# Pairwise attention pooling on one core: the first half head of a unit in two column parts, with chunk 0 of z between them

## The chip, the cores and the metric

One core of a Trainium2 chip. The metric is the device time of one execution in microseconds (us). PE is TensorE's matmul stream and PEld its weight loads; DVE is VectorE, ACT ScalarE, POOL GpSimd, SP SyncE with its DMA queue.

## The reference

For each of 2048 batches x is a 39 x 64 matrix. All 741 pairs of its rows are multiplied element by element, each product goes through a hidden layer with relu, and a head gives a logit for the pair. The softmax over the 741 logits weights the products, and their sum goes through a last column.

```python
row, col = np.triu_indices(F, k=1)
ip = x[:, row, :] * x[:, col, :]                              # 2048 x 741 x 64
hidden = relu(einsum('bpd,da->bpa', ip, W_w) + b_w)
logits = einsum('bpa,a->bp', hidden, W_h) + b_h[0]
a = softmax(logits, axis=1)[:, :, None]
y = sum(a * ip, axis=1) @ W_p + b_p
```

## The kernel before, in words

**Layout.** The batches stand in two halves of 1024, one on partitions 0 to 63 and one on 64 to 127 (D = 64 features). A *step* handles 4 batches of each half; there are 256 steps. Two steps are a *unit* (128 units), 16 steps are a *group* (16 groups). The pairs are laid out as 39 fields times 19 offsets, 741 per batch (PAIRS).

**The work of a step.** DVE multiplies the rows of x into `prod` (line 260, one instruction a step, four buffers). PE turns `prod` into `z` in three chunks, k = 0, 1, 2 (`hidden_layer`, line 417): 8 matmul calls of 64 rows x 32 columns of the array and 494 moving columns each. All is fp32, and each such call stands in the trace as two matmuls with a weight load each. `z` has two buffers, and chunk after chunk they alternate. ACT applies bias and relu to a chunk and writes `hidden` (`rectify`, line 344). When all three chunks of a step are in `hidden`, PE computes its logits in two halves of 8 calls with 371 or 370 columns (`first_half`, `second_half`, `logit_half`, line 449). They add into `logits`, two banks of PSUM that gather a whole group: POOL writes `head_w` per step so that only that step's rows of the result are other than zero (line 221). The two halves write the same banks from different row tiles, so `second_half` waits on `half_done` for the first to be complete.

**The work of a unit.** `cross_work` (line 410) transposes the rows of x for a coming unit (line 393) and forms gram matrices (line 404), from which the weighted sum is later taken without the products. DVE copies both out (lines 245, 246, 267); SP loads x, writes the gram matrices to DRAM and reads the needed bands back once a group.

**The end of a group.** DVE takes the maximum of the logits (line 273) and a bias from it (line 276). ACT computes the exponentials with their sum (line 352). In ACT's order this stands behind the relu of chunk 1 of the new group's second step (line 360). Only then does `logits_free` rise, PE may go on (wait in line 507), and `open_logits` starts the banks anew with 8 tiny calls of 2 columns (line 439). DVE then sums exponentials times values (line 282).

**PE's order** is written out by hand in `unit_work` (line 467). For a unit that begins with step s it is: first half of s, z(s+2, 1), second half of s, z(s+2, 2), first half of s+1, z(s+3, 0), second half of s+1, z(s+3, 1), cross work, z(s+3, 2), and, if `following`, z(s+4, 0), where z(a, k) is chunk k of step a. `body` is two such units; the loops of lines 505 and 509 run it, and the wait of line 507 and the opening of the logits stand ahead of each group's first body. The last group's loop (line 514) and three more units (lines 517 to 519) follow, then the last two steps' halves.

**Waits on PE.** `hidden_layer` waits for the step's products if k is 0 (line 421) and for the relu two chunks back, which frees the z buffer (line 423); line 424 is the instruction in which that wait stands in the trace. `first_half` waits for `head_w` and for the step's three relus (lines 457 to 459); `second_half` for `half_done` (line 463). On ACT, the relu of chunk 0 waits for the second half four steps back (line 342). On DVE, a product waits until chunk 2 of the step four before has been computed (line 259).

Of the kernel before, what the change touches and what calls it, by code (L numbers as in the profile page):

```python
# [5 lines left out]
def bass_pairwise_attention_pooling(  # L6
# [26 lines left out]
    A = w_hidden.shape[1]  # L33
# [4 lines left out]
    PAIRS = FIELDS * OFFSETS  # L38
# [15 lines left out]
    TILE = 32  # L54
# [3 lines left out]
    HCOLS = (PAIRS + 1) // 2  # L58
    THIRDS = 3
# [14 lines left out]
    with ctx:  # L74
        def sb(name, shape, dt=fp32):
            return ctx.enter_context(nc.sbuf_tensor(name, shape, dt))

        def ps(name, shape):
            return ctx.enter_context(nc.psum_tensor(name, shape, fp32))

        def sem(name):
            return ctx.enter_context(nc.semaphore(name))
# [13 lines left out]
        hidden = sb("hidden", [P, AHEAD, 2, 2 * PAIRS])  # L96
# [12 lines left out]
        logits = ps("logits", [P, 2, BANK])  # L109
# [6 lines left out]
        head_w_ready = sem("head_w_ready")  # L116
# [10 lines left out]
        z_claimed = sem("z_claimed")  # L127
        z_ready = sem("z_ready")
        hidden_ready = sem("hidden_ready")
        half_done = sem("half_done")  # L130
# [257 lines left out]
        def _(pe):  # L388
# [21 lines left out]
            def cross_work(m, slot, loads, with_x=True):  # L410

                pe.wait_ge(gram_copied, m + 1)
                if with_x:
                    transpose(slot, loads)
                gram_matrices(m + 1, slot).then_inc(cross_ready, 1)

            def hidden_layer(step, e, k):
                if isinstance(step, int) and step == 0:
                    pe.wait_ge(first_prod_ready if k == 0 else prod_ready, 1)
                elif k == 0:  # L420
                    pe.wait_ge(prod_ready, step + 1)
                if not (isinstance(step, int) and THIRDS * step + k < 2):
                    pe.wait_ge(hidden_ready, THIRDS * step + k - 1)
                nc.tensor.sem_inc(z_claimed, 1)
                for a in range(0, A, TILE):
                    for b in range(2):
                        for h in range(2):
                            row, col, first = h * D, (h ^ b) * A + a, 2 * PAIRS * b + CHUNK * k
                            last = nc.tensor.matmul(z[col:col + TILE, (THIRDS * e + k) % 2, b, 0:CHUNK],  # L429
                                                    w_tiles[row:row + D, col:col + TILE],  # L430
                                                    prod[row:row + D, e, first:first + CHUNK],
                                                    start=True, stop=True, tile_position=(row, col))
                last.then_inc(z_ready, 1)
# [6 lines left out]
                                         w_tiles[b * D:(b + 1) * D, 0:TILE], w_tiles[b * D:(b + 1) * D, 0:2],  # L440
                                         start=True, stop=True, skip_group_check=True, tile_position=(b * D, TILE * q))

            def logit_half(e, half):

                for q in range(QUADS):
                    for c in range(2):
                        part, row, b = half ^ c, c * A, q // 2
                        first, cols = q % 2 * PAIRS + part * HCOLS, HCOLS - part
                        last = nc.tensor.matmul(logits[TILE * q:TILE * (q + 1), part, 0:cols],  # L449
                                                head_w[row:row + A, e, b, :],  # L450
                                                hidden[row:row + A, e, b, first:first + cols],
                                                start=False, stop=True, skip_group_check=True,
                                                tile_position=(row, TILE * q))
                return last

            def first_half(step, e):
                pe.wait_ge(head_w_ready, step + 1)
                pe.wait_ge(hidden_ready, THIRDS * (step + 1))
                nc.tensor.sem_inc(z_claimed, 1)
                logit_half(e, e % 2).then_inc(half_done, 1)  # L460

            def second_half(step, e):
                pe.wait_ge(half_done, step + 1)
                nc.tensor.sem_inc(z_claimed, 1)
                logit_half(e, 1 - e % 2).then_inc(logits_done, 1)

            def unit_work(step, e, m=None, loads=None, with_x=True, following=True):

                e2, e3 = (e + 2) % AHEAD, (e + 3) % AHEAD
                first_half(step, e)  # L470
                hidden_layer(step + 2, e2, 1)
                second_half(step, e)
                hidden_layer(step + 2, e2, 2)
                first_half(step + 1, e + 1)
                hidden_layer(step + 3, e3, 0)
                second_half(step + 1, e + 1)
                hidden_layer(step + 3, e3, 1)
                if m is not None:
                    cross_work(m, e // 2, loads, with_x)
                hidden_layer(step + 3, e3, 2)  # L480
                if following:
                    hidden_layer(step + 4, e, 0)

            def body(k):
                unit_work(AHEAD * k, 0, 2 * k + 1, k + 3)
                unit_work(AHEAD * k + 2, 2, 2 * k + 2, k + 3)
# [13 lines left out]
            gram_matrices(0, 0).then_inc(cross_ready, 1)  # L500
            hidden_layer(1, 1, 1)
            hidden_layer(1, 1, 2)
            hidden_layer(2, 2, 0)
            cross_work(0, 1, 2)
            with pe.Fori(0, GROUPS - 1) as g:
                pe.wait_ge(logits_free, g + 1)
# [7 lines left out]
            with pe.Fori(BLOCKS - GROUP_BLOCKS, BLOCKS - 2) as k:  # L514
                body(k)
            step, m = STEPS - 2 * AHEAD, UNITS - 3
            unit_work(step, 0, m, with_x=False)
            unit_work(step + 2, 2, m + 1, with_x=False)
            unit_work(step + 4, 0, following=False)
            first_half(step + 6, 2)  # L520
            second_half(step + 6, 2)
            first_half(step + 7, 3)
# [26 lines left out]
```

## Time and profile before

| | |
|---|---|
| median of 3 runs | 1148.29 us (1147.86 to 1148.4) |
| profiled execution | 1149.74 us, its span 1147.6 us |
| granted clock of TensorE, mean | 0.995 |
| PE busy | 1123.0 us, 98% |
| DVE busy | 1008.6 us, 88% |
| ACT busy | 883.0 us, 77% |
| POOL busy | 338.3 us, 29% |

The profile's page comes from one execution. A group of instructions is one line, engine and operation, with its count and the mean length of one. Matmuls overlap in the array, so that the length of one isn't what it costs; in a timeline the distance from one start to the next group's start is. L12 is line 12 of the kernel. "x16" is the number of instructions merged in a row. PEldq is the sequencer that issues PE's instructions; its rows show branches, register instructions and waits.

### The profile page before, as it was taken

The numbers are of one execution on the slowest core, as the hardware profiler recorded it, in microseconds if no ns is written. First come the engines' busy times: TensorE is split into PE (matmuls) and PEld (weight loads), VectorE is DVE, ScalarE is ACT, GpSimd is POOL, SyncE is SP. The second block draws the span as 40 slices with busy tenths as digits, with TensorE's granted clock in tenths as the row PEclk, the third lists the DMA queues.
The fourth block names the chain that finished last, engine by engine and source line by source line (L and its number), as shares of the span: only waits on it lengthen the run. The fifth ranks groups of instructions, "written<-read, shape, count | busy, mean of one in ns | idle before, by whom it ended". The sixth has DMA issues, their size and how long they took to land.

```text
span 1147.6 us, 59469 instructions
## 1 busy us (share of the span) xinstructions
PE 1123.0 (98%) x25344; PEld 532.2 (46%) x25344; DVE 1008.6 (88%) x741; ACT 883.0 (77%) x929; POOL 338.3 (29%) x262
## 2 busy tenths in 40 slices
PE   6999999999999999999999999999999999999995
PEld 2444454444444444444444544444444444444442
DVE  7989989898898988989899898988989889898981
ACT  4777777787777778777787877878777787877873
POOL 2513214141141412314133141421414123142330
PEclk9999999999999999999999999999999999999998
DMA  2132131311313113131221312214121131312212
GB/s 44 36 48 40 32 46 42 46 32 38 45 37 46 41 34 45 39 45 36 43 41 36 45 39 39 43 33 50 37 46 39 36 45 33 49 37 42 43 22 20
DMA packets 255121, 45.67 MB, mean 40 GB/s; under 512 B 255072, under 2 KB 255072, under 8 KB 255072
## 3 DMA queue, kind: packets, MB, share of 16 engines
q1 hardware_dynamic: 254144, 45.17, 23.9%
q14 instruction: 37, 0.30, 0.1%
q8 instruction: 12, 0.20, 0.1%
q10 hardware_dynamic: 928, 0.00, 0.0%
HBM read 26.59 MB, written 18.54 MB: 39 GB/s over the span
## 4 chain that ended last, share of the span: by engine, by line
PE 98%; ACT 0%; SPq 0%; issue 0%; DVE 0%; DMA 0%; ACTq 0%; DVEq 0%
PE z L429 59%; PE logits L449 28%; PE cross L404 6%; PE cross L393 5%; ACT hidden L344 0%; DMA x_rows<-in_r_x_dram 0%; SPq L176 0%; SPq L150 0%; PE logits L439 0%; DVE neg_max L273 0%; DVE weighted L282 0%; ACT exps L352 0%; ACT x_scaled L337 0%; DVE x_wide L246 0%; DVE exp_bias L276 0%
## 5 line engine op out<-in xcount | busy, mean ns | idle before, releaser
L344 ACT ACTIVATE hidden<-z,b_col 128x988 f32<-128x988 f32 x768 | 819.5, 1084 | 237.2 <-PE z L429 236.6
L260 DVE TENSOR_TENSOR prod<-x_wide 128x2964 f32<-128x2964 f32 (+1 forms) x257 | 825.4, 3227 | 27.5 <-PE z L429 27.5
L429 PE MATMUL z<-prod,w_tiles 64*32 64x494 f32 x12288 | 791.6, 579 | 3.6 <-issue 2.1
L221 POOL COPY head_w<-head_cols 128x64 f32<-128x64 f32 x252 | 333.5, 1331 | 775.0 <-PE logits L449 775.0
L449 PE MATMUL logits<-hidden,head_w 64*32 64x370 f32 (+1 forms) x8192 | 439.1, 472 | 0.6 <-PE logits L449 0.4
L429 PEld LDWEIGHTS z<-prod,w_tiles 64*32 64x32 f32 x12288 | 236.5, 106 | 242.9 <-issue 139.3
L449 PEld LDWEIGHTS logits<-hidden,head_w 64*32 64x32 f32 x8192 | 186.8, 106 | 229.1 <-issue 225.7
L245 DVE COPY x_wide<-cross 128x312 f32<-128x312 f32 x128 | 61.1, 478 | 41.8 <-PE cross L404 39.7
L393 PEld LDWEIGHTS cross<-ident,x_rows 78*128 78x128 f32 x512 | 43.5, 142 | 109.6 <-issue 109.6
L267 DVE COPY gram_out<-cross 103x464 f32<-103x464 f32 x128 | 80.3, 628 | 4.5 <-PE cross L404 4.4
L404 PE MATMUL cross<-x_wide,x_scaled 64*39 64x58 f32 x4096 | 79.0, 215 | 0.0
L337 ACT ACTIVATE x_scaled<-x_wide,wp_col 128x312 f32<-128x312 f32 x128 | 70.2, 548 | 5.6 <-DVE x_wide L246 4.7
L393 PE MATMUL cross<-ident,x_rows 78*128 78x78 f32 x512 | 63.2, 247 | 6.9 <-DMA x_rows<-in_r_x_dram 6.9
L404 PEld LDWEIGHTS cross<-x_wide,x_scaled 64*39 64x39 f32 x4096 | 60.3, 112 | 12.1 <-issue 1.6
L273 DVE TENSOR_REDUCE neg_max<-logits 128x1 f32<-128x742 f32 x16 | 14.9, 930 | 49.9 <-PE logits L449 49.9
L246 DVE COPY x_wide<-cross 128x152 f32<-128x152 f32 x128 | 38.7, 302 | 0.0
L352 ACT ACTIVATE exps<-logits,exp_bias 128x742 f32<-128x742 f32 x16 | 14.0, 876 | 3.7 <-DVE exp_bias L276 3.7
L282 DVE CUSTOM_DVE_ANT_0 weighted<-exps,values 128x742 f32<-128x742 f32 x16 | 14.7, 921 | 1.0 <-ACT exps L352 1.0
L439 PEld LDWEIGHTS logits<-w_tiles 64*32 64x32 f32 x256 | 5.1, 106 | 7.6 <-issue 7.5
L288 DVE TENSOR_SCALAR y_all<-pooled,inv_sum,bp_col 128x1 f32 (+1 forms) x16 | 4.4, 273 | 3.0 <-DVE inv_sum L285 2.7
L337 ACT ACT_TABLE_LOAD x1 | 1.3, 1283 | 7.0 <-issue 7.0
L227 POOL COPY head_w<-head_cols 128x64 f32<-128x64 f32 x4 | 4.2, 1090 | 6.4 <-DMA head_cols<-in_L_rec_W_h_dram 6.4
(15 smaller groups left out, 17.3 us busy)
## 6 DMA issues: line engine op xcount, KB each, us to landing
x_rows<-in_r_x_dram SPq DMA_DIRECT2D x256, 78.0 KB
gram<-gram_out SPq DMA_DIRECT2D x512, 35.3 KB
values<-gram SPq DMA_DIRECT2D x128, 46.3 KB, 3.5
out_dram<-y_all SPq DMA_DIRECT2D x8, 1.0 KB, 4.0
w_tiles<-in_L_rec_W_w_dram SPq DMA_DIRECT2D x4, 16.0 KB, 2.2
head_cols<-in_L_rec_W_h_dram ACTq DMA_DIRECT2D x4, 0.2 KB, 2.4
wp_col<-in_L_rec_W_p_dram ACTq DMA_DIRECT2D x2, 0.2 KB, 2.4
b_col<-in_L_rec_b_w_dram ACTq DMA_DIRECT2D x2, 0.2 KB, 2.4
```

What stands on the lines that cost most here:

```text
L221: nc.gpsimd.tensor_copy(head_w[:, step % AHEAD, :, :], head_cols[:, :, at:at + TILE]).then_inc(head_w_ready, 1)
L245: nc.vector.tensor_copy(wide[:, :, :, 0:FIELDS], x_cols).then_inc(x_spread, 1)
L246: nc.vector.tensor_copy(wide[:, :, :, FIELDS:WIDE], x_cols[:, :, :, 0:OFFSETS]).then_inc(x_spread, 1)
L260: nc.vector.tensor_tensor(out, one, other, ALU.mult).then_inc(ready, 1)
L267: nc.vector.tensor_copy(gram_out[0:GROWS, slot, :, :, :], cross[0:GROWS, :, GCOLS].rearrange("p j (d w) -> p j d w", w=WIDE)).then_inc(gra ...
L273: nc.vector.tensor_reduce(neg_max[:, :], logits[:, :, 0:HCOLS], AX.XY, ALU.max, negate=True).then_inc(max_ready, 1)
L337: nc.scalar.mul(x_scaled[:, slot, :, :], x_wide[:, slot, :, 0:FIELDS], wp_col[:, 0:1]).then_inc(x_scaled_ready, 1)
L344: nc.scalar.activation(hidden[:, e, :, CHUNK * k:CHUNK * (k + 1)], z[:, (THIRDS * e + k) % 2, :, 0:CHUNK], ACT.Relu, bias=b_col[:, 0:1]).t ...
L393: last = nc.tensor.transpose(cross[:, c // 2, ROWS * (c % 2):ROWS * (c % 2 + 1)], x_rows[:, slot, c, :], ident[:, :])
L404: last = nc.tensor.matmul(cross[col:col + FIELDS, j, GCOLS.start + p * WIDE:GCOLS.start + (p + 1) * WIDE], x_scaled[row:row + D, slot, duo ...
L429: last = nc.tensor.matmul(z[col:col + TILE, (THIRDS * e + k) % 2, b, 0:CHUNK], w_tiles[row:row + D, col:col + TILE], prod[row:row + D, e, ...
L449: last = nc.tensor.matmul(logits[TILE * q:TILE * (q + 1), part, 0:cols], head_w[row:row + A, e, b, :], hidden[row:row + A, e, b, first:fir ...
```

## The change

`logit_half` takes a range of columns. In each unit the first half of the unit's first step is computed in two parts, columns 0 to 185 and 186 to 370 (369 in the narrower bank). Chunk 0 of step s+2, which the unit before ended with, stands between the two parts. The other half heads are as they were. The waits for `head_w` and the relus stand ahead of the first part alone, and `half_done` rises with the second part's last matmul. At the start z(2, 0) no longer stands ahead of the first cross work; it comes in the first unit. `following` goes.

```diff
--- before.py
+++ after.py
@@ -440,34 +440,40 @@
                                          w_tiles[b * D:(b + 1) * D, 0:TILE], w_tiles[b * D:(b + 1) * D, 0:2],
                                          start=True, stop=True, skip_group_check=True, tile_position=(b * D, TILE * q))
 
-            def logit_half(e, half):
+            def logit_half(e, half, columns=slice(0, HCOLS)):
 
                 for q in range(QUADS):
                     for c in range(2):
                         part, row, b = half ^ c, c * A, q // 2
-                        first, cols = q % 2 * PAIRS + part * HCOLS, HCOLS - part
-                        last = nc.tensor.matmul(logits[TILE * q:TILE * (q + 1), part, 0:cols],
+                        start, stop = columns.start, min(columns.stop, HCOLS - part)
+                        first = q % 2 * PAIRS + part * HCOLS
+                        last = nc.tensor.matmul(logits[TILE * q:TILE * (q + 1), part, start:stop],
                                                 head_w[row:row + A, e, b, :],
-                                                hidden[row:row + A, e, b, first:first + cols],
+                                                hidden[row:row + A, e, b, first + start:first + stop],
                                                 start=False, stop=True, skip_group_check=True,
                                                 tile_position=(row, TILE * q))
                 return last
 
-            def first_half(step, e):
-                pe.wait_ge(head_w_ready, step + 1)
-                pe.wait_ge(hidden_ready, THIRDS * (step + 1))
-                nc.tensor.sem_inc(z_claimed, 1)
-                logit_half(e, e % 2).then_inc(half_done, 1)
+            def first_half(step, e, columns=slice(0, HCOLS)):
+                if columns.start == 0:
+                    pe.wait_ge(head_w_ready, step + 1)
+                    pe.wait_ge(hidden_ready, THIRDS * (step + 1))
+                    nc.tensor.sem_inc(z_claimed, 1)
+                last = logit_half(e, e % 2, columns)
+                if columns.stop == HCOLS:
+                    last.then_inc(half_done, 1)
 
             def second_half(step, e):
                 pe.wait_ge(half_done, step + 1)
                 nc.tensor.sem_inc(z_claimed, 1)
                 logit_half(e, 1 - e % 2).then_inc(logits_done, 1)
 
-            def unit_work(step, e, m=None, loads=None, with_x=True, following=True):
+            def unit_work(step, e, m=None, loads=None, with_x=True):
 
                 e2, e3 = (e + 2) % AHEAD, (e + 3) % AHEAD
-                first_half(step, e)
+                first_half(step, e, slice(0, HCOLS // 2 + 1))
+                hidden_layer(step + 2, e2, 0)
+                first_half(step, e, slice(HCOLS // 2 + 1, HCOLS))
                 hidden_layer(step + 2, e2, 1)
                 second_half(step, e)
                 hidden_layer(step + 2, e2, 2)
@@ -478,8 +484,6 @@
                 if m is not None:
                     cross_work(m, e // 2, loads, with_x)
                 hidden_layer(step + 3, e3, 2)
-                if following:
-                    hidden_layer(step + 4, e, 0)
 
             def body(k):
                 unit_work(AHEAD * k, 0, 2 * k + 1, k + 3)
@@ -500,7 +504,6 @@
             gram_matrices(0, 0).then_inc(cross_ready, 1)
             hidden_layer(1, 1, 1)
             hidden_layer(1, 1, 2)
-            hidden_layer(2, 2, 0)
             cross_work(0, 1, 2)
             with pe.Fori(0, GROUPS - 1) as g:
                 pe.wait_ge(logits_free, g + 1)
@@ -516,7 +519,7 @@
             step, m = STEPS - 2 * AHEAD, UNITS - 3
             unit_work(step, 0, m, with_x=False)
             unit_work(step + 2, 2, m + 1, with_x=False)
-            unit_work(step + 4, 0, following=False)
+            unit_work(step + 4, 0)
             first_half(step + 6, 2)
             second_half(step + 6, 2)
             first_half(step + 7, 3)
```

## Rows read from the trace of the kernel before

**Rows 1.** The page: PE in the engine table, and the chain by engine and by line

```profile
PE 1123.0 (98%) x25344; PEld 532.2 (46%) x25344; DVE 1008.6 (88%) x741; ACT 883.0 (77%) x929; POOL 338.3 (29%) x262
...
PE 98%; ACT 0%; SPq 0%; issue 0%; DVE 0%; DMA 0%; ACTq 0%; DVEq 0%
PE z L429 59%; PE logits L449 28%; PE cross L404 6%; PE cross L393 5%; ACT hidden L344 0%; DMA x_rows<-in_r_x_dram 0%; SPq L176 0%; SPq L150 0%; PE logits L439 0%; DVE neg_max L273 0%; DVE weighted L282 0%; ACT exps L352 0%; ACT x_scaled L337 0%; DVE x_wide L246 0%; DVE exp_bias L276 0%
```

**Rows 2.** Timeline of PE, 501.8 to 514.2 us: start, us, instruction, count

```profile
502.45 1.89 PE L429 MATMUL z<-prod,w_tiles 64*32 64x494 f32 x32
504.14 0.83 PE L449 MATMUL logits<-hidden,head_w 64*32 64x371 f32 x16
504.85 1.06 PE L429 MATMUL z<-prod,w_tiles 64*32 64x494 f32 x16
505.68 0.86 PE L449 MATMUL logits<-hidden,head_w 64*32 64x370 f32 x16
506.30 1.06 PE L429 MATMUL z<-prod,w_tiles 64*32 64x494 f32 x16
...
510.62 0.62 PE L404 MATMUL cross<-x_wide,x_scaled 64*39 64x58 f32 x32
511.17 1.89 PE L429 MATMUL z<-prod,w_tiles 64*32 64x494 f32 x32
512.85 0.24 PE L439 MATMUL logits<-w_tiles 64*32 64x2 f32 x16
513.05 0.90 PE L449 MATMUL logits<-hidden,head_w 64*32 64x371 f32 x16
513.67 1.10 PE L429 MATMUL z<-prod,w_tiles 64*32 64x494 f32 x16
```

**Rows 3.** Timeline of ACT, 501.8 to 514.4 us

```profile
503.62 2.06 ACT L344 ACTIVATE hidden<-z,b_col 128x988 f32<-128x988 f32 x2 [0.88 <-PE z L429]
506.01 1.08 ACT L344 ACTIVATE hidden<-z,b_col 128x988 f32<-128x988 f32 x1 [0.33 <-PE z L429]
...
511.35 0.88 ACT L352 ACTIVATE exps<-logits,exp_bias 128x742 f32<-128x742 f32 x1
512.11 0.20 ACT L352 ACTIVATION_READ_ACCUMULATOR exps<-logits,exp_bias 128x1 f32 x1
```

**Rows 4.** PE's waits by line, three windows: length, first and last start

```profile
L424 PEldq EVENT_SEMAPHORE  x1: 51/51/51, 504.7 to 504.7; - x1
...
L507 PEldq EVENT_SEMAPHORE  x1: 51/51/51, 512.3 to 512.3; - x1
...
L507 PEldq EVENT_SEMAPHORE  x1: 51/51/51, 23.5 to 23.5; - x1
```

**Rows 5.** Timeline of PE's weight loads, around 504.8 and 512.4 us

```profile
504.82 0.21 PEld L429 LDWEIGHTS z<-prod,w_tiles 64*32 64x32 f32 x16 [0.53 <-issue]
...
512.43 0.17 PEld L439 LDWEIGHTS logits<-w_tiles 64*32 64x32 f32 x8 [0.26 <-issue]
```

**Rows 6.** Windows from one z(k=2) to the next: length, busy us per engine

```profile
502.45:511.17 8.72, 8.72 (x205) 4.04 (x197) 5.99 (x7) 6.78 (x8) 0.66 (x2) 1.00 0.66 56
511.17:520.03 8.86, 8.86 (x220) 4.94 (x213) 8.66 (x10) 7.63 (x10) 1.95 (x2) 1.00 0.17 35
520.03:528.74 8.71, 8.71 (x204) 4.03 (x197) 8.71 (x6) 6.78 (x8) 4.49 (x1) 1.00 0.16 35
```

**Rows 7.** Line 439, all 16 openings: lengths, first and last start

```profile
L439 PE MATMUL logits<-w_tiles x256: 164/167/188, 23.7 to 1071.6; 64*32 64x2 f32 x128
```

**Rows 8.** Timeline of PE at the start, 17 to 25 us

```profile
20.82 1.99 PE L429 MATMUL z<-prod,w_tiles 64*32 64x494 f32 x32 [1.56 <-ACT hidden L344]
...
23.72 0.27 PE L439 MATMUL logits<-w_tiles 64*32 64x2 f32 x16
24.23 0.86 PE L449 MATMUL logits<-hidden,head_w 64*32 64x371 f32 x16 [0.25 <-ACT hidden L344]
```

## The prediction

> **What bounds the kernel now.** I read the page's engine table and chain first: PE is busy 98% of the span, and the chain is PE's own work, z chunks 59% and logit halves 28% [rows 1]. The end moves by what PE's stream gains or loses, so I read that stream by its start times. (A matmul's recorded length contains its pipeline, so I take start to start.) In an ordinary unit [rows 2] a z chunk takes 0.83 us (504.85 to 505.68) and a logit half 0.62 us (505.68 to 506.30). Two chunks side by side, from 502.45, reach the next first half at 504.14: 1.69 us, of which the first has 0.86 and ends its columns at 503.31.
>
> One gap stands out: from the first half at 504.14 to the next z at 504.85 it is 0.71 us, not 0.62, so PE waits 0.09 us. The ACT rows say for what [rows 3]. A z buffer is free when its relu is done. The relu of the chunk behind the cross work (k = 2 of the step before, started 502.45) runs from 503.62 for 1.08 us to 504.70; PE's wait of line 424 runs at 504.7 [rows 4] and the weights come at 504.82 [rows 5]. From this chunk to the next one in its buffer it is 2.40 us (504.85 - 502.45), and PE's own work between is 0.86 + 0.83 + 0.62 = 2.31.
>
> The second place is the start of a group of 16 steps, 15 times behind the first. There PE waits until ACT has read the logits for the exponentials (line 507), then opens the banks (line 439), then runs the first half. The unit that contains this takes 8.86 us, the others 8.71 or 8.72 [rows 6]. Seven and one give 69.83 us, fifteen times 1047.5, and the openings lie 1047.9 us apart [rows 7]: these two kinds of unit are the kernel. unit_work runs 127 times, 16 of them behind an opening, 111 ordinary.
>
> **Part 1: the first half in two column parts.** Columns stay the same, 371 (370) against 186 + 185 (184). Added are 16 weight loads and 16 matmuls a unit (8 calls, each in two passes). A z chunk has 123 columns more than a half and takes 0.21 us more, 1.7 ns a column; for 371 columns that is 0.63, so next to nothing of the half's 0.62 us is fixed. And pairs of weight load and matmul can come densely: the gram matrices bring 32 from 510.62 to 511.17, 17 ns each [rows 2]; a part has 16 in 0.31 us, 19 ns each. So I take 0.01 us for the split, from the nearer row. A gain is excluded, as no column goes. The upper bound is the opening: 16 pairs of 2 columns take 0.20 us (512.85 to 513.05) [rows 2]; if that came on top of the columns, it would be 0.20 a part, 0.40 a unit.
>
> The Trainium skill, "TensorE: Matmul & The Clock Gate", section "Wait — 56ns, not 53.3ns?", says that matmuls start no closer than about 25 ns, however few columns they have. By that, an estimate, a part would take 16 x 25 = 400 ns and the two parts 0.18 us more than the half now, and the kernel some 1175 us. The gram matrices' 17 ns speak against it, and the measured row decides.
>
> **Part 2: z chunk 0 in an ordinary unit.** Before: z(k=2), z(0), first half, z(1). After: z(k=2), part a, z(0), part b, z(1). The 0.09 us wait of z(1) is for the relu of z(k=2), and between these two PE has the very same work as before. From 503.31 it would be ready at 503.31 + 0.31 + 0.83 + 0.31 + 0.01 = 504.77, and the buffer comes only at 504.85. The stall stays and takes in the split's 0.01: net **nothing**; a split that costs over 0.08 is paid beyond that. Who is next in line: z(0) starts at 503.62, its relu 1.16 us behind that (as 504.85 to 506.01 [rows 2, 3]) at 504.78, and ends 1.08 later at 505.86; z(2), which needs that buffer, is due at 506.30. The second half keeps z(1) between it and part b, so its wait on half_done stays covered. DVE's products wait for chunk k = 2 of a step, which doesn't move; POOL waits for second halves and SP for the cross work, which keep their places. No DMA is added or moved.
>
> **Part 3: the start of a group.** Here a chunk moves past a wait. ACT starts the exponentials at 511.35 behind a relu and ends, with the read of the sum, at 512.31 [rows 3]; PE's wait of line 507 runs at 512.3 [rows 4]. PE's last z(k=2) starts at 511.17 and has its columns through at 512.03. Now z(0) of the next step fills 512.03 to 512.85, and the wait, the loop's branches and the opening's first weights (512.43 [rows 5]) lie beneath it; only the opening's 0.20 is seen. After the change z(0) stands behind wait, opening and part a, and nothing covers the wait. When does part a start? The first group's entry has the same instructions without cover: wait at 23.5 [rows 4], opening at 23.72, half at 24.23 [rows 8], 0.7 from the wait. From 512.3 that is 513.0, close to where the half starts now (513.05). So all of z(0) comes on top: part a at 513.05, z(0) 513.37, part b 514.20, z(1) 514.51 against 513.67, a loss of 0.84 us. The bounds: if opening and half follow the wait as closely as they follow z(0) now (first matmul 512.46, 0.03 behind its weights, half 0.20 later), only 512.46 - 512.03 = 0.43 is lost, less the 0.04 by which such a unit is otherwise late (8.86 - 8.71 + 0.09 - 0.20 = 0.04): 0.39. Above: z(0) brings waits of its own (lines 421 and 424) behind a short part a, at most 0.1 us more, 0.94. I take **0.82**, since rows 8 show the uncovered entry itself: 15 x 0.82 = **12.3 us**.
>
> **Part 4: the ends.** At the start z(2, 0) stood ahead of the first cross work and waited there for a relu (its row of two chunks has 1.99 us, elsewhere 1.89 [rows 2, 8]); it won't now, 0.1 gained once, and the issue behind a short part a may take it. I take nothing. The tail keeps its pieces.
>
> **Sum.** 0 + 12.3 + 0. The profiled execution took 1149.74 us (span 1147.6) and would take 1162.0; the median of the runs is 1148.29, 1.45 lower, and gives **1160.6**, 1.1% slower. A measurement of this kernel can tell about 0.2% (2.3 us) from no change.
>
> **The rivals.**
> *The stall goes with the pair (faster).* If the 0.09 came from ACT having two relus side by side, parting the chunks would remove it: 111 x 0.09 = 10.0 us. With the group's start costing nothing that is 1138; with my 0.82, 1150.6. It decides while a group's start costs under 0.67 us (10.0 / 15). For it: ACT's row of two relus, 2.06 us [rows 3]. Against it: the relu that is waited for is the first of the two and starts 0.31 us behind its chunk's last column, not behind another relu. Chance 0.03 for 1138, 0.04 for 1150.6.
> *Nothing moves.* Were the wait of line 507 over before 512.03, z(0) would move for free: 1148.3. The read of the sum at 512.11 speaks against it. Chance 0.04.
> *Narrow parts don't shrink with their columns.* At the opening's 0.20 a part: (0.40 - 0.08) x 111 + 0.40 x 16 + 12.3 = 54 us, 1202. Half way, 0.09 to 0.10 a part: (0.18 - 0.08) x 111 + 0.18 x 16 + 12.3 = 26 us, 1175. For it: the trace has no pair of 185 columns. Against it: the 17 ns of rows 2. Chance 0.03 for the half way and 0.02 for more. The Trainium skill's 25 ns, above, would lead to the first of these.
>
> **How the numbers follow.** The forecast has 0.84. Its own bounds are 15 x 0.39 and 15 x 0.94: 1154.1 to 1162.4, the lower end unlikely as it contradicts rows 8. Above I add 0.02 us a unit for the rounding of start times and for a split a little dearer than I hold, 2.2 us. The range 1155 to 1164.6 leaves out the rivals' 0.16. Faster by over 0.2%: 0.04; within 0.2%: 0.07 (no move, and most of 1150.6); slower: 0.89.
>
> **What would show it.** Right: ordinary units still 8.71 us, both parts 0.31, and z(1) still 2.40 behind z(k=2); group-start units 9.7 us, with PE empty for about 0.43 us between z(k=2) and the opening and again up to part a; openings 1060 us apart. Wrong: units of 8.62 with z(1) right behind part b (first rival); the opening right behind z(k=2) (second); parts over 0.35 us and units over 8.75 (third).

## The result and the profile after

The changed kernel takes **1162.22 us** (median of 4 runs, 1162.08 to 1162.81) against 1148.35 for the kernel before: ratio 1.012, 95% interval 1.0106 to 1.0134, 13.9 us slower. The profiled execution has a span (from the first instruction to the last) of 1160.3 us, against 1147.6.

The page of the changed kernel: engines, and the chain by engine.

```profile
PE 1128.6 (97%) x27376; PEld 571.9 (49%) x27376; DVE 1011.5 (87%) x741; ACT 897.6 (77%) x929; POOL 266.0 (23%) x262
...
PE 95%; ACT 2%; issue 2%; SPq 0%; DVE 0%; DMA 0%; ACTq 0%; DVEq 0%
```

The chain was PE's alone [rows 1]; now ACT and "issue" have 2% each. The timeline of PE in the changed kernel shows where they enter, first at a group's start, then in the ordinary unit behind it:

```profile
517.04 1.06 PE L429 MATMUL z<-prod,w_tiles 64*32 64x494 f32 x16
518.33 0.27 PE L439 MATMUL logits<-w_tiles 64*32 64x2 f32 x16 [0.23 <-ACT exps L352]
518.88 0.55 PE L450 MATMUL logits<-hidden,head_w 64*32 64x186 f32 x16 [0.28 <-issue]
519.30 1.06 PE L429 MATMUL z<-prod,w_tiles 64*32 64x494 f32 x16
520.12 0.55 PE L450 MATMUL logits<-hidden,head_w 64*32 64x185 f32 x16
520.43 1.07 PE L429 MATMUL z<-prod,w_tiles 64*32 64x494 f32 x16
...
526.75 1.06 PE L429 MATMUL z<-prod,w_tiles 64*32 64x494 f32 x16
527.60 0.52 PE L450 MATMUL logits<-hidden,head_w 64*32 64x186 f32 x16
527.92 1.03 PE L429 MATMUL z<-prod,w_tiles 64*32 64x494 f32 x16
528.75 0.52 PE L450 MATMUL logits<-hidden,head_w 64*32 64x185 f32 x16
529.15 1.06 PE L429 MATMUL z<-prod,w_tiles 64*32 64x494 f32 x16
```

**The ordinary unit** is as before. z(1) still starts 2.40 us behind z(k=2) (529.15 - 526.75, as 504.85 - 502.45 [rows 2]), the parts take 0.31 to 0.32 us each, and 0.08 of the stall is left between part b and z(1) (0.40 instead of 0.32).

**The group's start** has the loss. z(k=2) has its columns through at 517.04 + 0.86 = 517.90. The opening comes at 518.33: 0.43 us with nothing to do, until ACT has read the logits. From the opening to part a it is 0.55 us, where the opening cost 0.20 before: 0.35 more. The sequencer's instruction for the inner loop's registers shows why, in the changed kernel (line 512) and in the kernel before (line 509):

```profile
L512 PEldq FUSED_REGOPS  x1: 133/133/133, 518.5 to 518.5; - x1
...
L509 PEldq FUSED_REGOPS  x1: 132/132/132, 512.6 to 512.6; - x1
```

It is as long in both. Before, it ran while the array computed z(0) (512.03 to 512.85); now it runs behind the opening's start at 518.33, and the waits of the half come behind it, with nothing to cover them. From part a to z(0) it is 0.42 us for 0.31 us of columns: 0.11 more. Together 0.89, and the 0.04 that such a unit was late elsewhere is gone: 0.85, which is 9.71 - 8.86. Over the fifteen group starts the unit takes 9.62 to 9.83 us, 9.70 in the mean, so the mean loss is 0.84. The windows of the changed kernel, from one z(k=2) to the next, for the group-start unit, an ordinary one and one of the slightly longer units ("odd" from here on):

```profile
517.04:526.75 9.71, 9.20 (x235) 4.50 (x229) 9.52 (x10) 7.75 (x10) 0.77 (x2) 1.00 0.15 32
526.75:535.46 8.71, 8.71 (x219) 4.33 (x213) 8.71 (x6) 6.89 (x8) 4.49 (x1) 1.00 0.16 35
...
287.37:296.14 8.77, 8.77 (x220) 5.19 (x212) 7.65 (x5) 6.91 (x8) 1.57 (x2) 1.00 0.36 55
```

**The odd unit** of 8.77 us is new; there are some 20 of 8.74 to 8.77 us, all behind the branch of the inner loop, where as many others still take 8.71. The weight loads of z(0) in such a unit (288 us), in a unit behind the same branch where nothing is lost (271 us), and the end of the odd unit:

```profile
288.49 0.39 PEld L429 LDWEIGHTS z<-prod,w_tiles 64*32 64x32 f32 x16
...
271.11 0.21 PEld L429 LDWEIGHTS z<-prod,w_tiles 64*32 64x32 f32 x16 [0.15 <-issue]
...
294.12 1.12 PE L429 MATMUL z<-prod,w_tiles 64*32 64x494 f32 x16
295.18 0.49 PE L393 MATMUL cross<-ident,x_rows 78*128 78x78 f32 x4
```

In the odd unit the 16 loads of z(0) take 0.39 instead of 0.21 us: two of the eight tiles start some 0.16 us ahead of the others. From z(1) to the last chunk before the transposes the first matmuls of the eight tiles are still spread over 0.14 us, against 0.05 to 0.08 in the other unit. The transposes begin 1.06 us behind that chunk (294.12 to 295.18) instead of 1.00, and with that the unit is 0.06 us late. That the transposes wait for the last of the tiles is my reading of this; no run tests it alone.

All 16 openings in the changed kernel, for [rows 7]:

```profile
L439 PE MATMUL logits<-w_tiles x256: 161/168/188, 22.8 to 1084.4; 64*32 64x2 f32 x128
```

The first is 0.9 us earlier, as z(2, 0) no longer stands ahead of it. The fifteen intervals are 13.7 us longer (1061.6 against 1047.9), of which 0.9 only gives back what the first opening gained. The whole loss is told by the windows from one z(k=2) to the next, as they also hold what stands behind the last opening: 15 x 0.84 = 12.6 us for the group starts, 20 x 0.055 = 1.1 for the odd units, and 0.3 for the second unit of the first group, which takes 9.05 us against 8.71 before. Together 14.0, where the medians of the runs say 13.9.

The spans differ by 12.7 only, because the profiled execution of the kernel before, which took 1149.74 us where its median is 1148.35, had a slow end. The windows of the second unit of the first group and of the end, from the last cross work on, in the changed kernel, and of the same end in the kernel before:

```profile
31.14:40.19 9.05, 9.05 (x220) 4.59 (x213) 9.05 (x6) 6.96 (x8) 7.06 (x3) 1.00 0.17 37
1135.37:1160.30 24.93, 11.78 (x263) 4.91 (x256) 3.13 (x7) 9.20 (x10) 0.00 (x0) 0.81 0.24 23
...
1121.83:1147.63 25.80, 11.98 (x248) 4.91 (x240) 3.13 (x7) 9.07 (x10) 0.00 (x0) 0.79 0.25 22
```

Its end took 0.87 us more, and the unit ahead of it 0.39 more (8.68 against 8.29), together 1.3.

### The profile page after: what moved, and what is told of

Same layout as the page of the kernel before. It is cut to its first block, busy times and chain, and to the rows that moved or that the text cites. A ratio compares the mean times of both kernels' runs of the same rounds, so it can differ in the third digit from the quotient of the medians.

```text
span 1160.3 us, 63471 instructions
## 1 busy us (share of the span) xinstructions
PE 1128.6 (97%) x27376; PEld 571.9 (49%) x27376; DVE 1011.5 (87%) x741; ACT 897.6 (77%) x929; POOL 266.0 (23%) x262
## 4 chain that ended last, share of the span: by engine, by line
PE 95%; ACT 2%; issue 2%; SPq 0%; DVE 0%; DMA 0%; ACTq 0%; DVEq 0%
PE z L429 57%; PE logits L450 28%; PE cross L404 5%; PE cross L393 4%; ACT exps L352 1%; ACT hidden L344 1%; PE logits L439 0%; DMA x_rows<-in_r_x_dram 0%; SPq L176 0%; SPq L150 0%; DVE neg_max L273 0%; DVE weighted L282 0%; ACT x_scaled L337 0%; ACTq L343 0%; DVE x_wide L246 0%
## 5 line engine op out<-in xcount | busy, mean ns | idle before, releaser
L344 ACT ACTIVATE hidden<-z,b_col 128x988 f32<-128x988 f32 x768 | 834.4, 1087 | 235.7 <-PE z L429 223.3
L429 PE MATMUL z<-prod,w_tiles 64*32 64x494 f32 x12288 | 825.6, 579 | 4.0 <-issue 2.5
L450 PE MATMUL logits<-hidden,head_w 64*32 64x186 f32 x10224 | 473.1, 410 | 4.8 <-issue 4.1
L221 POOL COPY head_w<-head_cols 128x64 f32<-128x64 f32 x252 | 261.1, 1040 | 861.3 <-PE logits L450 861.3
L450 PEld LDWEIGHTS logits<-hidden,head_w 64*32 64x32 f32 x10224 | 228.3, 106 | 296.6 <-issue 290.2
L439 PE MATMUL logits<-w_tiles 64*32 64x2 f32 x256 | 4.3, 176 | 3.5 <-ACT exps L352 3.5
```

The source lines that it names most:

```text
L221: nc.gpsimd.tensor_copy(head_w[:, step % AHEAD, :, :], head_cols[:, :, at:at + TILE]).then_inc(head_w_ready, 1)
L344: nc.scalar.activation(hidden[:, e, :, CHUNK * k:CHUNK * (k + 1)], z[:, (THIRDS * e + k) % 2, :, 0:CHUNK], ACT.Relu, bias=b_col[:, 0:1]).t ...
```

## The experiments

The theory: the loss is chunk 0 of z moved past the wait for the logits, and nothing else. The rivals: the split (more and shorter instructions), and the interleaved order as such.

**e1: the split alone**, in the order of before (shown against the kernel before; `logit_half` and `first_half` are those of the changed kernel).

```diff
-                first_half(step, e)
+                first_half(step, e, slice(0, HCOLS // 2 + 1))
+                first_half(step, e, slice(HCOLS // 2 + 1, HCOLS))
                 hidden_layer(step + 2, e2, 1)
```

> The first half in two parts that stand side by side, in the order of the kernel before (z chunk 0 stays at the end of the unit before). Theory (the move past the wait of the logits costs, not the split): the split's 0.01 us goes into the 0.09 us stall; 1148.5 us, ordinary units 8.71 us, group-start units 8.87. Rival (the 16 added pairs of weight load and matmul a unit cost): a good part of the +13.9 us stays, 1155 to 1162.

Measured 1149.61 us against 1148.79 for the kernel before on that chip, ratio 1.0006 (0.9997 to 1.0016): no difference that can be told. Two windows of e1:

```profile
442.79:451.66 8.87, 8.87 (x236) 5.20 (x229) 8.67 (x10) 7.63 (x10) 1.95 (x2) 1.00 0.20 42
451.66:460.37 8.71, 8.71 (x219) 4.32 (x213) 8.71 (x6) 6.78 (x8) 4.49 (x1) 1.00 0.16 35
```

The ordinary unit is unchanged. The group-start unit takes 8.86 to 9.02 us, 8.93 in the mean, so the trace shows about 15 x 0.07 = 1.0 us of cost for the split, too little to tell in the time. The split isn't the cause of the 13.9 us.

**e2: the move alone**, no split (shown against the changed kernel).

```diff
-                first_half(step, e, slice(0, HCOLS // 2 + 1))
+                first_half(step, e)
                 hidden_layer(step + 2, e2, 0)
-                first_half(step, e, slice(HCOLS // 2 + 1, HCOLS))
```

> z chunk 0 stands behind the whole first half instead of at the end of the unit before; no split. Theory: all of the loss at a group's start stays (15 x 0.84 = 12.6 us), ordinary units 8.71 us with the same 2.40 us from z(k=2) to z(1), and the odd units of 8.76 us of the changed kernel are gone if they come from the short part: 1161 us. Rival (split): back to 1148 to 1150.

Measured 1163.82 us against 1148.79, ratio 1.0134 (1.0118 to 1.0151). The loss is there without the split, and a little more than all of it (15.0 us, where the changed kernel lost 13.9): group starts of 9.74 in the mean, and some ten units of 8.77 or more at the beginning and the end, not all of them behind a branch, which I had expected to be gone. PE at a group's start in e2:

```profile
517.27 1.06 PE L429 MATMUL z<-prod,w_tiles 64*32 64x494 f32 x16
518.56 0.27 PE L439 MATMUL logits<-w_tiles 64*32 64x2 f32 x16 [0.23 <-ACT exps L352]
519.10 0.86 PE L450 MATMUL logits<-hidden,head_w 64*32 64x371 f32 x16 [0.27 <-issue]
519.72 0.65 PE L429 MATMUL z<-prod,w_tiles 64*32 64x494 f32 x8
...
522.14 1.06 PE L429 MATMUL z<-prod,w_tiles 64*32 64x494 f32 x16
```

The same 0.43 of wait (518.13 to 518.56) and 0.54 to the half; but from the half to z(0) 0.62, its columns: behind a whole half the issue of z(0) is in time. The 0.11 belong to the short part. e2 doesn't save them, though: z(0) and z(1) now stand side by side, and z(2), which needs the buffer of z(0), comes at 522.14, 2.42 us behind z(0). PE's own work between is 0.83 + 0.83 + 0.62 = 2.28, so 0.14 us is lost there. The 2.42 are near the 2.40 of [rows 2], so I take it for the same stall, that of a relu, at another chunk.

**e3: chunk 0 ahead of the wait at a group's start.** To leave z(0) between the parts elsewhere, the first body of a group is written by itself. Part of the edit, against the changed kernel; the last group is changed in the same way, and `ahead=True` leaves z(0) out of the body's first unit:

```diff
             with pe.Fori(0, GROUPS - 1) as g:
+                hidden_layer(GROUP_STEPS * g + 2, 2, 0)
                 pe.wait_ge(logits_free, g + 1)
                 nc.tensor.sem_inc(z_claimed, 1)
                 open_logits()
-                with pe.Fori(0, GROUP_BLOCKS) as w:
+                body(GROUP_BLOCKS * g, ahead=True)
+                with pe.Fori(1, GROUP_BLOCKS) as w:
                     body(GROUP_BLOCKS * g + w)
```

> The changed kernel, but at a group's start z chunk 0 is issued ahead of the wait for the logits (the first body of a group stands by itself); elsewhere it stays between the two parts. Theory: the wait is covered again, group-start units 8.87 us, 1149.3 us (about 1 us of odd units left). Rival (something that the new order does in every unit): stays over 1155.

Measured **1248.53 us**, ratio 1.088. Neither theory has such a time. The units at the start of a group that the outer loop's jump back leads to took 14 to 17 us, nearly all others 8.71. The page's instruction queue in e3 reads

```profile
q8 instruction: 146, 2.39, 0.8%
```

and in the changed kernel 13 packets. So this run asked another question than mine, and e8 and e7 take up its two halves.

**e8: the kernel before with the body written twice**, the order of its work unchanged.

```diff
-                with pe.Fori(0, GROUP_BLOCKS) as w:
+                body(GROUP_BLOCKS * g)
+                with pe.Fori(1, GROUP_BLOCKS) as w:
                     body(GROUP_BLOCKS * g + w)
```

> The kernel before, in its own order, with the first body of each group written out ahead of the inner loop (the loop then runs three times), so that PE's code in the outer loop is twice as long. If the 100 us that the kernel with z(0) ahead of the wait lost come from fetching instructions (its instruction queue moved 146 packets instead of 13), this one loses about as much, near 1235 us, with some 140 packets. If they came from that kernel's order, this one takes 1148.3 us.

Measured 1268.14 us against 1149.15, ratio 1.1032 (1.101 to 1.1054), 119 us more from code length alone. The instruction queue on e8's page and in the window from 481 to 499 us, then the window of a group-start unit, and its PE:

```profile
q8 instruction: 141, 2.31, 0.8%
...
q8 instruction: 4, 0.07, 1.5%
...
481.55:498.29 16.74, 12.47 (x220) 5.83 (x212) 11.55 (x10) 7.60 (x10) 1.52 (x2) 0.80 0.11 24
```

```profile
481.55 1.89 PE L429 MATMUL z<-prod,w_tiles 64*32 64x494 f32 x32
486.40 0.27 PE L439 MATMUL logits<-w_tiles 64*32 64x2 f32 x16 [2.96 <-issue]
486.84 1.45 PE L449 MATMUL logits<-hidden,head_w 64*32 64x371 f32 x6 [0.17 <-issue]
489.43 0.85 PE L449 MATMUL logits<-hidden,head_w 64*32 64x370 f32 x5 [1.13 <-issue]
```

Behind the outer loop's jump back PE stands without instructions ("issue"), 3.2 us before the opening and again within the half. In the whole unit it is empty for 4.3 us (16.74 - 12.47), and its busy time is 3.6 us more than the 8.86 of the kernel before, at a granted clock of 0.80 against 1.00; I can't say how much of that is the clock. The last group, which no jump leads to, starts with a unit of 8.86 us. The kernel before has 12 packets in all, so (141 - 12) / 14 jumps is 9.2 packets more for each turn of the outer loop; four of them fall into the window of 481 to 499 us, the others come while PE works. The Trainium skill, "Runtime: NRT & Kernel Launch", section "Instruction fetch mechanics", has instructions come in blocks of 16 KiB and a taken branch whose target isn't held force a fetch. The packets agree (2.31 MB / 141 = 16 KB). With one body in the outer loop, some 800 instructions of PE (x204 and x197 a unit [rows 6]), the 12 packets show that nothing was fetched again from turn to turn; with two, 1600, it was.

**e7: the new order in every second unit**, which covers the wait without longer code. A body has two units, and groups begin with a body; only the second unit of a body is called with `between` and `following`, and so has z(0) between the parts. Part of the edit:

```diff
                 first_half(step, e, slice(0, HCOLS // 2 + 1))
-                hidden_layer(step + 2, e2, 0)
+                if between:
+                    hidden_layer(step + 2, e2, 0)
                 first_half(step, e, slice(HCOLS // 2 + 1, HCOLS))
...
                 hidden_layer(step + 3, e3, 2)
+                if following:
+                    hidden_layer(step + 4, e, 0)
```

> The new order (part a, z chunk 0, part b) in every second unit alone, the one that doesn't follow a loop's branch; in the other units z chunk 0 stays at the end of the unit before, and so ahead of the wait for the logits, and the two parts stand side by side. The instructions are as many as in the changed kernel. Theory (the loss is the chunk moved past that wait, and the odd 0.05 us units come from the branch ahead of a short part): group-start units back to 8.87 to 9.0 us as with the split alone, ordinary units 8.71, no units of 8.76: 1149.0 us. Rival (the interleaving itself costs, half of the units have it): about 1155.

Measured 1150.23 us against 1149.15, ratio 1.0007 (0.9997 to 1.0017): the whole loss is gone while half of the units keep the interleaved order. Three windows of e7, a group's start, one unit with z(0) between and one without:

```profile
441.96:450.92 8.96, 8.96 (x236) 6.26 (x228) 8.76 (x10) 7.61 (x10) 1.73 (x2) 1.00 0.18 37
450.92:459.63 8.71, 8.71 (x220) 4.33 (x212) 8.71 (x6) 6.90 (x8) 4.49 (x1) 1.00 0.16 35
459.63:468.34 8.71, 8.71 (x220) 4.45 (x213) 8.71 (x6) 6.77 (x8) 6.27 (x3) 1.00 0.17 36
```

The group starts take 8.96 in the mean, about as with the split alone. Between the first group and the last units no ordinary unit takes more than 8.71; the units with z(0) between no longer follow a branch.

**e4: the exponentials one relu earlier**, in the changed kernel.

```diff
-                        if s == 1 and k == 1 and ended is not None:
+                        if s == 1 and k == 0 and ended is not None:
```

> The changed kernel with the exponentials one relu earlier in ACT's order (behind chunk 0 of the group's second step instead of chunk 1). The logits come free 0.4 us earlier, and opening and part a with them. If that wait is all that counts at a group's start: 15 x 0.4 = 6 us back, 1156 us. But the relu of chunk 1 now runs behind the exponentials (to about 513.04 on the clock of the kernel before) and z chunk 0 needs its buffer, so z(0) would start near 513.2 instead of 512.95, and z(1) 0.2 us earlier than in the changed kernel: 3 us back, 1159 us. I hold with 1159.

Measured 1157.13 us, ratio to before 1.0074 (1.0057 to 1.0091), 8.3 us above the kernel before instead of 13.9. I had held with 1159 and missed; the other number, 1156, was nearer. PE of e4:

```profile
514.75 1.06 PE L429 MATMUL z<-prod,w_tiles 64*32 64x494 f32 x16
515.66 0.27 PE L439 MATMUL logits<-w_tiles 64*32 64x2 f32 x16
516.20 0.55 PE L450 MATMUL logits<-hidden,head_w 64*32 64x186 f32 x16 [0.28 <-issue]
516.63 1.06 PE L429 MATMUL z<-prod,w_tiles 64*32 64x494 f32 x16
```

The columns of z(k=2) end at 515.61 and the opening follows at 515.66: of 0.43 us of wait 0.05 is left, and the group-start unit takes 9.33 instead of 9.70 in the mean, 15 x 0.37 = 5.5 us. The delayed relu of chunk 1 cost nothing that can be seen: it started at 515.41, and z(0) at 516.63 came 0.43 behind part a, as it did without the delay (0.42). So the two terms stand apart: 0.37 to 0.43 us a group is the wait for ACT, the rest is issue (instructions that the sequencer works through) that nothing covers.

**e6: the half in four parts**, in the order of before, to measure what narrow parts cost (shown against the kernel before, again with the `logit_half` and `first_half` of the changed one).

```diff
-                first_half(step, e)
+                for at in range(0, 372, 93):
+                    first_half(step, e, slice(at, min(at + 93, HCOLS)))
```

> The first half of a unit's first step in four parts of 93 (92) columns side by side, in the order of the kernel before. By columns alone (and 0.01 a split) all of it goes into the stall: 1149 us. By the gram matrices' 17 ns a pair, 16 pairs take 0.27 us, the four parts 1.09 instead of 0.62 us: (0.47 - 0.09) x 111 + 0.47 x 16 = 50 us, 1198. By the opening's 0.20 us for 16 pairs of the same 64 x 32 tiles: 0.80 us, (0.18 - 0.09) x 111 + 0.18 x 16 = 13 us, 1161. I take the last.

Measured 1162.12 us against 1149.15, ratio 1.011 (1.009 to 1.013). PE of e6, first in a unit behind the inner loop's branch, then in the next one:

```profile
501.14 0.99 PE L450 MATMUL logits<-hidden,head_w 64*32 64x93 f32 x64
501.99 1.06 PE L429 MATMUL z<-prod,w_tiles 64*32 64x494 f32 x16
...
509.99 0.98 PE L450 MATMUL logits<-hidden,head_w 64*32 64x93 f32 x63
510.76 1.06 PE L429 MATMUL z<-prod,w_tiles 64*32 64x494 f32 x15
```

64 pairs take 0.85 us behind the branch and 0.77 otherwise, 12 to 13 ns a pair, or 0.19 to 0.21 for a part of 16. So about 0.20, the opening's time, is the least that a part took on these tiles, and it doesn't come on top of the columns. A part of 186 columns (0.31 us) lies above it, one of 93 (0.155 by its columns) below. The time came out near my 1161, but I had 0.09 us in every ordinary unit; the windows have 0.05 (8.76) in those without a branch and 0.14 (8.85) in those behind one.

**e5: uneven chunks of z**, in the kernel before. Part of the edit:

```diff
-    CHUNK = 2 * PAIRS // THIRDS
+    SIZES = (512, 512, 458)
+    STARTS = (0, SIZES[0], SIZES[0] + SIZES[1])
```

(in the relu and in `hidden_layer`, STARTS[k] and SIZES[k] take the place of CHUNK * k and CHUNK.)

> The kernel before with z chunks of 512, 512 and 458 columns instead of 3 x 494; nothing else. From z(k=2) to z(1) two things run: PE's chunks and half (now 2.31 us) and the chunk, its relu and the release (2.40 us). z(k=2) loses 36 columns and z(0) gains 18: PE's side becomes 2.31 - 0.06 + 0.03 = 2.28; the release's side loses 0.06 us of the chunk's columns and 72 of 988 elements of the relu, 0.07 us: 2.27. Theory (the 0.09 us stall is z(k=2)'s relu chain against PE's work between, whatever stands in which order): it vanishes in 111 units, ordinary units 8.62 to 8.63, 1138.5 us. Rival (the stall belongs to two chunks side by side): 1148.

Measured **1140.22 us** against 1149.15, ratio 0.9919 (0.9902 to 0.9935): faster than both kernels. PE of e5 in an ordinary unit:

```profile
490.70 1.86 PE L430 MATMUL z<-prod,w_tiles 64*32 64x458 f32 x32
492.35 0.83 PE L450 MATMUL logits<-hidden,head_w 64*32 64x371 f32 x16
492.98 1.09 PE L430 MATMUL z<-prod,w_tiles 64*32 64x512 f32 x16
...
499.32 1.86 PE L430 MATMUL z<-prod,w_tiles 64*32 64x458 f32 x32
```

From the first half to z(1) it is 0.63 us, the columns and no stall, and the unit takes 8.62 (499.32 - 490.70). The group-start units stay at 8.88, so the gain is in the ordinary ones. The chunks still stand side by side. So the stall was the chain chunk, relu, release against PE's work between, as [rows 2, 3] told.

**e9: the changed kernel with the same uneven chunks.**

> The changed kernel with z chunks of 512, 512 and 458 columns. Theory (two separate things: the relu chain of z(k=2), which the sizes cure in either order, and the chunk past the wait, which they don't): the 111 ordinary units lose their 0.09 us, the 15 group-start units keep their 0.84, 1162.2 - 10 = 1152 us; 1153 if the late issue behind a loop's branch, hidden in the stall until now, shows. Rival (the interleaved order needs the stall elsewhere, in the relu of z(0), which now is 36 elements longer): 1158 to 1162.

Measured 1158.94 us, ratio to before 1.0091 (1.0074 to 1.0108): 9.9 us above the kernel before instead of 13.9, so 4 us gained and not 10. The number is near my rival's, but its mechanism isn't what the windows of e9 show (a unit not behind a branch, one behind it, one not):

```profile
276.79:285.41 8.62, 8.62 (x219) 4.28 (x212) 7.66 (x5) 6.94 (x8) 1.71 (x2) 1.00 0.17 35
285.41:294.23 8.82, 8.82 (x220) 5.62 (x213) 7.65 (x5) 7.00 (x8) 1.49 (x2) 1.00 0.39 58
294.23:302.85 8.62, 8.62 (x220) 4.26 (x213) 6.02 (x7) 6.94 (x8) 0.75 (x2) 1.00 0.42 54
```

The 62 units that follow no branch have lost all of the stall, though the relu of z(0) is as long in them. Those behind the inner loop's branch take 8.63 to 8.91 us. The late issue behind branch and short part, which the 0.09 us stall mostly swallowed in the changed kernel, now shows in full; 46 such units take 8.77 in the mean, 0.15 above 8.62, 7.0 us; I had put it at 1 us more than the 1.1 of the changed kernel. So of the 10 us 5.9 go there, and 1.5 in the group starts, which take 9.80 us in the mean, against 9.70 in the changed kernel.

## Why the prediction was right, and where it missed

1160.6 us was forecast, 1162.22 measured, inside the range of 1155 to 1164.6. The mechanism, a chunk moved past the wait for the logits, is the one that the runs show; e2 and e7 settle it, and e4 tells its two terms apart.

**Part 1, the split:** right for the ordinary units, which e1 has unchanged. At the group starts, where the prediction put 0.01 us for it, e1's trace has some 0.07 us each. The upper bound, 0.20 a part on top of the columns, was not the right shape: in e6 a part took 0.19 to 0.21 in place of its columns, not beside them. The 25 ns a matmul of the Trainium skill, "TensorE: Matmul & The Clock Gate", section "Wait — 56ns, not 53.3ns?", don't hold on these tiles, with 12 to 13 ns a pair in e6; the measured number decides.

**Part 2, the ordinary unit:** right for those without a branch, with 2.40 us from z(k=2) to z(1) to the digit. It missed the odd units: I looked for what is queued behind each wait, but not at what the sequencer (the part of PE that issues its instructions) has to do between z(k=2) and a short part behind a loop's branch. In the changed kernel that is 1.1 us. That the branch and the short part together make them is supported by e7, where none is left once no z(0) stands there; why only some half of the units behind a branch are odd stays open.

**Part 3, the group's start:** the mechanism and its place were right, and 0.82 was forecast against 0.84 in the mean. The working itself gave 0.84; the 0.02 taken off it had no reason. Inside, the terms differ, and that they add up so well is partly luck: z(0) behind the short part came 0.11 us late, where I had put 0 to 0.1 into the bound and nothing into the sum, while part a came 0.04 us earlier than I had it (1.84 us behind z(k=2), not 1.88) and the 0.04 that such a unit was late further on went away. I had the half start 0.7 us behind the wait, and it came 518.88 - 518.2 = 0.7. In rows 8 the gap ahead of the half is put down to a relu, and not to issue as here, but from the opening to the half it is much the same (0.51 against 0.55). The low bound, opening and half as close as before, was refuted (0.55, not 0.20). A count of the wait alone would have given 15 x 0.43 = 6.5 us, half of the loss.

**Part 4, the ends:** nearly right. The first opening came 0.9 us early and the first group gave it back. The first group's second unit took 0.3 us more than before, which I hadn't in the sum; e1 (9.04) and e2 (9.06) have it too, e5 and e9 not, and its cause is open.

**The sum** was short by 1.6 us: 1.1 for the odd units, which it didn't have, and 0.3 each for part 3 and the first group, as near as the trace tells.

**The rivals:** the pair as the cause of the stall fell with the changed kernel's own 2.40 us, and e5 settled it: the stall goes while the pair stays. "Nothing moves" fell with the 0.43 us for which PE stands empty in the changed kernel. "Narrow parts don't shrink" fell with e1.

What stays open besides: where e2 gets its units of 8.77 at the beginning and the end, and why in e1 and e7 some group-start units take up to 9.04 us.

## What to carry to other kernels

A wait that costs nothing does so because of the work issued ahead of it; before a piece is moved, ask which waits it crosses, in each of the loops that run it, and price them by an entry of the loop that has no cover (0.84 us here, with a wait of 0.43), not by the length of the wait. A steady short stall on a double buffer is a race between two sums, and resizing the pieces (512, 512, 458 columns for 3 x 494) can settle it without a change of order: 0.8% here. Such a stall can also hide a cost beneath it (the late issue of e9), so look again once it is cured.

## What the runs showed of the hardware that I had not expected

- Writing out one more copy of a loop's body cost 119 us (e8) and 100 us (e3, which has another change too): with twice the code in the outer loop each of its turns fetched some nine packets of 16 KB, and PE stood empty for 4.3 us of the unit behind the jump back. TensorE's granted clock fell with it, to 0.80 in that unit and to a mean of 0.96, from 0.995.
- Eight tiles of which two start z(0) 0.16 us ahead of the others are still spread over 0.14 us at the unit's last chunk ahead of the transposes, instead of 0.08; the 0.06 us is lost only ahead of the transposes.
- Weight load and matmul on 64 x 32 tiles came every 12 to 13 ns where the columns didn't hold them back (64 pairs in 0.77 to 0.85 us in e6, 16 in 0.20 us at the opening), and in no run here faster.
